# A graph attention stack of three layers: z1 and the probabilities turned by VectorE blocks and DMA instead of TensorE

## The chip, the cores and the metric

The kernel runs on one core of a Trainium2 chip. The metric is the device time of one execution in microseconds. One execution of each kernel was taken by the hardware profiler; its page and its trace are what this document reads.

## The reference

64 graphs of 128 nodes with 256 features go through three layers of graph attention and an MLP, each followed by a layer norm with learned scale and shift; the input is added at the end and normalised once more. Cut to what matters:

```python
x = node_features                       # 64 x 128 x 256
for l in range(3):
    si = x @ attn_w[l, :d]
    sj = x @ attn_w[l, d:]
    scores = si[:, :, None] + sj[:, None, :] + attn_b[l]
    scores = jnp.where(scores >= 0, scores, 0.2 * scores)
    scores = jnp.where(mask, scores, -jnp.inf)
    attn = jax.nn.softmax(scores, axis=-1)
    agg = jnp.einsum('bij,bjd->bid', attn, x)
    h = layernorm(x + agg, g1[l], beta1[l])
    ff = gelu(h @ W1[l] + b1[l]) @ W2[l] + b2[l]    # 256 -> 1024 -> 256
    x = layernorm(h + ff, g2[l], beta2[l])
y = layernorm_plain(node_features + x)
```

## The kernel before

Everything is fp32, and each product is made of three products of split operands (hi x hi, hi x lo, lo x hi). A unit u is four graphs in one layer: 16 groups by 3 layers give 48 units, and step t works on several units at once: the MLP of unit t, the mixing of unit t+1, the scores of unit t+2, the dots of unit t+3, the second norm of unit t-1, and in the last layer the output of units t-2 and t-3. X (all features) stays in SBUF. Each engine's program is written out by hand as start(), step(t, ...) and finish(); run_steps (line 250) calls them for every engine with the same flags, and semaphores tie the engines together. Within an engine the order is the one that step() lists.

TensorE's step (1068): two blocks of the first multiplication (first_product, 1015, 6 matmuls of 512 columns per block of 128 hidden features, into one of three PSUM banks ps_hid), the mixing of unit t+1 (mix_neighbours, 992), six more blocks, spread_scores (974: sj, one number per node, is spread over 128 partitions by four transposes into ps_scores), the second multiplication of graphs 0 and 1 (second_product, 1036), transpose_z (1004, eight transposes into ps_mix), graph 2, transpose_probs (984, four transposes into ps_scores), graph 3.

ScalarE's step (671): gelu (625) on the eight blocks, each an activation in PSUM and a copy to act_hi; then x_high, normalise1 (z1 of unit t+1, 600), softmax_numerators (576), h_high (613: scale and shift of the norm on ps_mix, then the copy ht_hi), pt_high (587), normalise2 (608).

VectorE's step (898): add_mlp (824), then act_low (816) of the eight blocks with other work between them: statistics2, add_mix (774: the mix divided by the row sums, plus X, to res1), compare (725), statistics1, the aggregations; then masked_scores (739), x_low, leaky_minimum (747), invert_sums (755), token_dots (703), h_low (809), pt_low (767). A block of the first multiplication may start once act_low has emptied its bank.

GpSimd's step (536): scale_residual (500) and shift_residual (508) make q = z1 * g1 + (beta1 + b2); offsets (422); scales1 and scales2 (457, the reciprocal standard deviations); normalise3 (479, last layer); scale_x and shift_x (282, 287), which are products and sums over 1024 columns.

SyncE's step (374) issues the adjacency load of unit t+3 (load_adj, 306), in the two first layers the stores of the next layer's split weights (store_piece, 323) and their loads (load_parts, 334), and in the last layer the load of the input and the store of the output.

Of the kernel before, what the change touches and what calls it, by code (L numbers as in the profile page):

```python
# [18 lines left out]
def gnn_layers_resnorm_kernel(nc, x, adj, attn_w, attn_b, W1, b1, W2, b2, g1, beta1, g2, beta2, y_dram):  # L19
# [24 lines left out]
    GD = G * D  # L44
    assert N == P and T == 512 and NG == 16 and KD == 2 and KF == 8

    with ExitStack() as ctx:
# [20 lines left out]
        w2_parts = nc.dram_tensor("w2_parts", [L - 1, 2, KF * D // T, P, T], F32, kind="Internal").ap()  # L68

# [22 lines left out]
        neg_sj = sb("neg_sj", [P, G])  # L92
        neg_scores = sb("neg_scores", [P, T])
# [3 lines left out]
        row_inv = sb("row_inv", [P, G])  # L97
        pt_hi = sb("pt_hi", [P, T], F32R)
# [4 lines left out]
        res1 = sb("res1", [P, GD])  # L103
# [4 lines left out]
        q = sb("q", [P, GD])  # L108
        ht_hi = sb("ht_hi", [P, KD, T], F32R)
        ht_lo = sb("ht_lo", [P, KD, T], F32R)  # L110
# [8 lines left out]

        x_input = w2_raw[:, 0:G, :].rearrange("p b d -> p (b d)")  # L120
# [8 lines left out]
        ps_hid = [psum(f"ps_hid{i}", [P, T]) for i in range(3)]  # L129
        ps_scores = psum("ps_scores", [P, T])  # L130
# [12 lines left out]
        ident_done = sem("ident_done")  # L143
        w1_split = sem("w1_split")
# [10 lines left out]
        neg_si_done = sem("neg_si_done")  # L155
        blocked_done = sem("blocked_done")
# [6 lines left out]
        row_inv_done = sem("row_inv_done")  # L163
        pt_mm = sem("pt_mm")
        pt_hi_done = sem("pt_hi_done")
# [4 lines left out]
        res1_done = sem("res1_done")  # L170
# [3 lines left out]
        z1_done = sem("z1_done")  # L174
        q_step = sem("q_step")
        zt_mm = sem("zt_mm")
        ht_step = sem("ht_step")
        ht_hi_done = sem("ht_hi_done")
        ht_lo_done = sem("ht_lo_done")
# [39 lines left out]

        def row(params, u):  # L220

            return params[:, bass.ds(layer(u), 1), :].rearrange("p o d -> p (o d)")
# [27 lines left out]
        def run_steps(eng, start, step, finish):  # L250

            start()
            step(0, close=False, raw=1)
# [12 lines left out]
            with eng.Fori(LAST + 3, U - 3) as t:  # L272
                step(t, out=True, write=True)
            step(U - 3, out=True, write=True, dots=False)
            step(U - 2, out=True, write=True, dots=False, scores=False)
            step(U - 1, out=True, write=True, before_last=True, dots=False, scores=False, mix=False)
# [24 lines left out]
        def _(sp):  # L301
# [72 lines left out]
            def step(t, dots=True, scores=True, mix=True, mlp=True, close=True, out=False, write=False,  # L374
# [3 lines left out]
                if piece is not None:  # L378
                    store_piece(*piece)
# [5 lines left out]
                if dots:  # L385
                    load_adj(t + 3)
# [736 lines left out]
```

## Time and profile before

| | |
|---|---|
| median of 3 runs | 1297.09 us (1296.25 to 1297.32) |
| profiled execution | 1296.4 us, span 1294.6 us |
| TensorE (PE) | 1241.7 us busy, 96% |
| VectorE (DVE) | 1011.7 us busy, 78% |
| ScalarE (ACT) | 1068.2 us busy, 83% |
| GpSimd (POOL) | 841.1 us busy, 65% |
| bytes moved | 64.25 MB by 69814 packets |

The span runs from the first to the last instruction. Busy time counts an engine's instructions only; what bounds the kernel is read from the chain of work that ended last, and what a step costs from the time between the same pieces of two steps. SP (SyncE) has no busy time, it issues transfers; a transfer's row gives the time from its issue to its landing.

### The profile page before, as it was taken

Reading aid. Unit: us, or ns where it says so; the run is one execution under the profiler, and the core shown is the slowest. Engines: PE = TensorE matmul, PEld = TensorE weight load, DVE = VectorE, ACT = ScalarE, POOL = GpSimd, SP = SyncE. Lnnn points to the kernel's source line nnn. Section 1 sums busy time; section 2 is a strip of 40 time slices with the busy share of each in tenths; the row PEclk is TensorE's granted clock in tenths of the full one; section 3 lists DMA queues with packets and bytes.
Section 4 is the critical chain, followed back from the end, with each engine's and each line's share of the span. In section 5 each row is a group of like instructions: output and inputs, shape, how many; then the busy total and the mean of one; then the engine's idle time right before and its main releaser. Section 6 shows DMA issues by size and latency. Waiting matters only on the chain.

```text
span 1294.6 us, 28014 instructions
## 1 busy us (share of the span) xinstructions
PE 1241.7 (96%) x8256; PEld 1135.8 (88%) x8256; DVE 1011.7 (78%) x2794; ACT 1068.2 (83%) x1917; POOL 841.1 (65%) x940
## 2 busy tenths in 40 slices
PE   1799999999999999999999999999999999999993
PEld 1799999999989998999899989998999999999983
DVE  5677877787777777877877777778898899889766
ACT  1788888888888888888888888888888888888871
POOL 3547666766566556666675656565677777777766
PEclk9799999999999999999999999999999999999997
DMA  8800100010000231100100000030111111111111
GB/s 230 278 26 25 49 25 25 27 31 9 8 8 16 74 139 40 35 24 26 41 32 9 8 16 8 9 132 24 41 42 41 65 57 41 41 65 57 50 49 65
DMA packets 69814, 64.25 MB, mean 50 GB/s; under 512 B 7169, under 2 KB 60161, under 8 KB 69761
## 3 DMA queue, kind: packets, MB, share of 16 engines
q1 hardware_dynamic: 63008, 59.52, 14.1%
q10 hardware_dynamic: 6752, 4.08, 1.1%
q8 instruction: 26, 0.43, 0.1%
q14 instruction: 28, 0.22, 0.1%
HBM read 46.81 MB, written 16.78 MB: 49 GB/s over the span
## 4 chain that ended last, share of the span: by engine, by line
PE 95%; ACTq 1%; POOL 1%; DVE 1%; ACT 1%; issue 0%; DMA 0%; POOLq 0%; DVEq 0%; SPq 0%
PE ps_hid L1029 28%; PE ps_mlp L1055 14%; PE ps_mlp L1050 14%; PE ps_mlp L1051 14%; PE ps_hid L1033 14%; PE ps_mix L970 5%; PE ps_mix L1011 3%; PE ps_scores L989 2%; PE ps_scores L980 2%; ACTq L644 1%; POOL w_raw L485 0%; POOL scratch L467 0%; DMA out_dram<-w_raw 0%; DVE stats L792 0%; DVE dot_junk L717 0%
## 5 line engine op out<-in xcount | busy, mean ns | idle before, releaser
L1050 PE MATMUL ps_mlp<-w_hi,act_hi 128*128 128x256 f32 x1536 | 384.2, 289 | 0.0
L1051 PE MATMUL ps_mlp<-w_lo,act_hi 128*128 128x256 f32 x1536 | 372.4, 281 | 0.0
L821 DVE TENSOR_TENSOR act_lo<-ps_hid,act_hi 128x512 fp32r<-128x512 f32 x384 | 258.2, 683 | 139.8 <-ACT act_hi L633 136.2
L630 ACT ACTIVATE ps_hid<-ps_hid,b_cols 128x512 f32<-128x512 f32 x384 | 254.2, 662 | 114.7 <-PE ps_hid L1033 88.2
L1051 PEld LDWEIGHTS ps_mlp<-w_lo,act_hi 128*128 128x128 f32 x1536 | 289.6, 189 | 0.1
L1050 PEld LDWEIGHTS ps_mlp<-w_hi,act_hi 128*128 128x128 f32 x1536 | 289.2, 188 | 0.1
L1029 PE MATMUL ps_hid<-ht_hi,w_hi 128*128 128x512 f32 x768 | 241.9, 396 | 1.9 <-ACT ht_hi L623 1.9
L1029 PE MATMUL ps_hid<-ht_hi,w_lo 128*128 128x512 f32 x768 | 242.0, 396 | 0.0
L1033 PE MATMUL ps_hid<-ht_lo,w_hi 128*128 128x512 f32 x768 | 240.4, 394 | 0.0
L633 ACT ACTIVATE act_hi<-ps_hid 128x512 fp32r<-128x512 f32 x384 | 230.2, 600 | 12.1
L285 POOL TENSOR_TENSOR X<-X,g_rows 128x1024 f32 (+1 forms) x46 | 110.6, 2404 | 193.9 <-ACT X L597 193.9
L1055 PE MATMUL ps_mlp<-w_hi,act_lo 128*128 128x256 f32 x1536 | 213.9, 282 | 0.0
L1055 PEld LDWEIGHTS ps_mlp<-w_hi,act_lo 128*128 128x128 f32 x1536 | 195.6, 188 | 0.0
L1033 PEld LDWEIGHTS ps_hid<-ht_lo,w_hi 128*128 128x128 f32 x768 | 145.2, 189 | 34.3
L1029 PEld LDWEIGHTS ps_hid<-ht_hi,w_lo 128*128 128x128 f32 x768 | 145.3, 189 | 34.0
L1029 PEld LDWEIGHTS ps_hid<-ht_hi,w_hi 128*128 128x128 f32 x768 | 138.7, 189 | 27.2 <-issue 2.2
L467 POOL TENSOR_TENSOR scratch<-scratch,minus_half 128x4 f32<-128x4 f32 x112 | 147.1, 1314 | 9.3
L427 POOL TENSOR_SCALAR offset<-offset,neg_si 128x128 f32<-128x128 f32 x192 | 71.9, 375 | 124.6 <-DVE offset L735 110.9
L792 DVE BATCH_NORM_STATS2 stats<-res 128x6 f32<-128x256 f32 x384 | 133.9, 410 | 0.0
L505 POOL TENSOR_TENSOR q<-z,g_rows 128x1024 f32<-128x1024 f32 x48 | 115.5, 2407 | 10.4 <-DVE res L831 10.4
L512 POOL TENSOR_TENSOR q<-q,c_rows 128x1024 f32<-128x1024 f32 x48 | 118.3, 2464 | 0.0
L290 POOL TENSOR_TENSOR X<-X,beta_rows 128x1024 f32 (+1 forms) x46 | 110.5, 2403 | 7.7 <-POOL X L285 6.9
(71 smaller groups left out, 2000.8 us busy)
## 6 DMA issues: line engine op xcount, KB each, us to landing
adj_in<-in_adj_dram SPq DMA_DIRECT2D x47, 256.0 KB, 2.8
w_raw<-in_x_dram SPq DMA_DIRECT2D x15, 512.0 KB, 3.4
out_dram<-w_raw SPq DMA_DIRECT2D x15, 512.0 KB, 3.3
X<-in_x_dram SPq DMA_DIRECT2D x1, 6144.0 KB, 24.9
w_raw<-in_L_gnn_W_dram SPq DMA_DIRECT2D x4, 1024.0 KB, 11.8
w_parts<-piece_hi SPq DMA_DIRECT2D x16, 256.0 KB, 2.1
w_parts<-w_raw SPq DMA_DIRECT2D x16, 256.0 KB, 2.1
w_raw<-in_L_gnn_W_dram ACTq DMA_DIRECT2D x2, 1024.0 KB, 10.1
```

The costliest lines, as they stand in the source:

```text
L467: pool.tensor_tensor(rstd, var, minus_half[:, :], ALU.pow).then_inc(norm_step, 1)
L505: pool.tensor_tensor(by_graph(q[:, :]), by_graph(z1[:, :]), rows4(g1_rows, u), ALU.mult).then_inc(q_step, 1)
L512: pool.tensor_tensor(by_graph(q[:, :]), by_graph(q[:, :]), rows4(c1_rows, u), ALU.add).then_inc(q_step, 1)
L630: act.activation(ps_hid[c % 3][:, :], ps_hid[c % 3][:, :], ACT.Gelu, bias=col(b1_cols, u, c)).then_inc(gelu_done, 1)
L633: act.activation(act_hi[:, c, :], ps_hid[c % 3][:, :], ACT.Copy).then_inc(act_hi_done, 1)
L792: dve.bn_stats(stats[:, b, :], src(b)).then_inc(stats_done, 1)
L821: dve.tensor_tensor(act_lo[:, c, :], ps_hid[c % 3][:, :], act_hi[:, c, :].bitcast(F32), ALU.subtract).then_inc(act_lo_done, 1)
L1029: pe.matmul(dst, w[:, k, cols], ht_hi[:, k, :], start=(n + k == 0), stop=False)
L1033: last = pe.matmul(dst, w1_hi[:, k, cols], ht_lo[:, k, :], start=False, stop=(k == KD - 1))
L1050: pe.matmul(dst, act_hi[:, c, tok], w2_hi[:, c, :], start=(c == 0), stop=False)
L1051: pe.matmul(dst, act_hi[:, c, tok], w2_lo[:, c, :], start=False, stop=False)
L1055: last = pe.matmul(dst, act_lo[:, c, tok], w2_hi[:, c, :], start=False, stop=(c == KF - 1))
```

## The change

The 16 transposes of a step on TensorE go away. Four things take their place, and the pipeline gets one step deeper (the mix of unit t+2, the scores of unit t+3, the dots of unit t+4 in step t).

- sj: VectorE's token_dots writes it per node as before; SyncE stores it to DRAM turned, as 4 x 128 single numbers, and loads it back as one row spread to all partitions (sj_rows). masked_scores reads sj_rows in SBUF.
- The probabilities: VectorE divides them by the row sums and adds the identity (walk), so that the mix gives x + agg in PSUM and add_mix and res1 go away. VectorE then turns each 32 x 32 block (p_blocks), SyncE stores 256 KB to DRAM and loads it back in four transfers that put the blocks in their places (pt_raw). The high part is made by GpSimd, the low part by VectorE.
- z1: normalise1 and statistics1 read ps_mix in PSUM; VectorE turns the blocks (z_blocks), SyncE stores 512 KB and loads it back in four transfers (zt_raw); ScalarE and VectorE make the high and low part.
- The scale and shift of the first norm are folded into W1 and b1 (scale_w1 on GpSimd, fold_beta1 on TensorE in the head), so h_high's two scalings go away. The residual q is written into X.

ps_scores becomes the fourth bank of ps_hid; only the head uses it for transposes. The core of the diff, steps cut to what is moved:

```diff
-        ps_hid = [psum(f"ps_hid{i}", [P, T]) for i in range(3)]
-        ps_scores = psum("ps_scores", [P, T])
+        ps_hid = [psum(f"ps_hid{i}", [P, T]) for i in range(4)]
+        ps_scores = ps_hid[3]
...
+            def spread_sj(u):
+                sp.wait_ge(dots_done, 2 * G * u + 2 * G)
+                sp.dma_start(sj_parts.rearrange("b i -> i b"), neg_sj[:, :]).then_inc(sj_stored, 16)
+                sp.wait_ge(sj_stored, 16 * u)
+                sp.wait_ge(neg_scores_done, u)
+                sp.dma_start(sj_rows[:, :], sj_parts.rearrange("(o b) i -> o (b i)", o=1).broadcast_to([P, T])
+                             ).then_inc(sj_in, 16)
+                hold(sp, sj_in, 16 * u)
+            def turn_p(u):
+                hold(sp, p_blocks_done, u - 1)
+                sp.dma_start(p_parts, neg_scores[:, :]).then_inc(p_stored, 16)
+                hold(sp, p_stored, 16 * (u - 1))
+                hold(sp, pt_done, u)
+                quarters = p_parts.rearrange("(a s) (c n) -> c s a n", a=C, c=C)
+                for c in range(C):
+                    sp.dma_start(pt_raw[c * Q:(c + 1) * Q, :, :], quarters[c]).then_inc(pt_in, 16)
+                hold(sp, pt_in, 16 * C * (u - 1))
+            def store_z(u):
+                sp.wait_ge(z1_blocks_done, u)
+                sp.dma_start(z_parts, z1_blocks[:, :]).then_inc(z1_stored, 16)
+            def load_z(u):
+                sp.wait_ge(z1_stored, 16 * u)
+                sp.wait_ge(zt_lo_done, u)
+                quarters = z_parts.rearrange("(a s) (c n) -> c s a n", a=C, c=C)
+                for c in range(C):
+                    sp.dma_start(zt_raw[c * Q:(c + 1) * Q, :, :, :].rearrange("p a n r -> p a (n r)"),
+                                 quarters[c]).then_inc(zt_in, 16)
+                hold(sp, zt_in, 16 * C * u)
...
             # SyncE, step(t), after the transfers of the last layer's input and output
                 if dots:
-                    load_adj(t + 3)
+                    load_adj(t + 4)
+                if piece is not None:
+                    store_piece(*piece)
+                if scores:
+                    turn_p(t + 3)
+                if mix:
+                    store_z(t + 2)
+                    load_z(t + 2)
+                if dots:
+                    hold(sp, adj_landed, 16 * t + 64)
+                    spread_sj(t + 4)
...
             # GpSimd, step(t)
-                if mlp:
-                    scale_residual(t)
-                if piece is not None:
-                    split_piece(*piece)
-                if scores:
-                    offsets(t + 2)
-                if mix:
-                    scales1(t + 1)
-                if close:
-                    scales2(t - 1)
-                if mlp:
-                    shift_residual(t)
+                if mix:
+                    pt_high(t + 2)
+                if close:
+                    scales2(t - 1)
+                if scores:
+                    offsets(t + 3)
+                if ahead:
+                    residual(t + 1)
+                if piece is not None:
+                    split_piece(*piece)
                 if out:
                     normalise3(t - 2)
+                if mix:
+                    scales1(t + 2)
                 if close and update and not before_last:
                     scale_x(pool, t - 1)
                     shift_x(pool, t - 1)
...
             # ScalarE, step(t), behind the eight gelu
                 if scores:
-                    x_high(t + 2)
-                if mix:
-                    normalise1(t + 1)
-                if scores:
-                    softmax_numerators(t + 2)
-                if mix:
-                    h_high(t + 1)
-                if scores:
-                    pt_high(t + 2)
+                    softmax_numerators(t + 3)
+                    x_high(t + 3)
+                if ahead:
+                    z_high(t + 1)
                 if close and update:
                     normalise2(t - 1)
+                if mix:
+                    normalise1(t + 2)
...
+            def walk(u):
                 dve.wait_ge(prob_done, G * u + G)
+                need(dve, walk_done, G * u)
                 dve.reciprocal(row_inv[:, :], row_sum[:, :]).then_inc(row_inv_done, 1)
+                dve.wait_ge(row_inv_done, u + 1)
+                for b in range(G):
+                    tok = slice(b * N, (b + 1) * N)
+                    dve.scalar_tensor_tensor(prob[:, tok], prob[:, tok], row_inv[:, b:b + 1], ident[:, :], ALU.mult,
+                                             ALU.add).then_inc(walk_done, 1)
+            def p_blocks(u):
+                dve.wait_ge(walk_done, G * u + G)
+                dve.transpose(neg_scores[:, :].rearrange("p (c b r) -> p c b r", c=C, b=G),
+                              prob[:, :].rearrange("p (b c s) -> p c b s", b=G, c=C)).then_inc(p_blocks_done, 1)
...
             # VectorE, step(t), the new order
                 if close:
                     add_mlp(t - 1)
                 low(0)
+                if close:
+                    statistics2(t - 1)
                 low(1)
                 if close:
                     aggregate2(t - 1)
+                if mix:
+                    pt_low(t + 2)
+                low(2)
+                if scores:
+                    compare(t + 3)
+                low(3)
+                low(4)
+                if scores:
+                    masked_scores(t + 3)
+                low(5)
+                if scores:
+                    leaky_minimum(t + 3)
+                low(6)
+                low(7)
+                if mix:
+                    statistics1(t + 2)
+                    aggregate1(t + 2)
                 if out:
                     add_input(t - 2)
+                    statistics3(t - 2)
+                    aggregate3(t - 2)
+                if scores:
+                    walk(t + 3)
+                    p_blocks(t + 3)
+                if ahead:
+                    z_low(t + 1)
+                if scores:
+                    x_low(t + 3)
+                if dots:
+                    token_dots(t + 4, 0)
+                if mix:
+                    z_blocks(t + 2)
+                if dots:
+                    token_dots(t + 4, 1)
...
             # TensorE, step(t)
                 if mlp:
-                    first_product(t, 0, first_of)
-                    first_product(t, 1, first_of)
-                if mix:
-                    mix_neighbours(t + 1)
-                if mlp:
-                    for c in range(2, KF):
-                        first_product(t, c, first_of)
-                if scores:
-                    spread_scores(t + 2)
+                    for c in range(KF):
+                        first_product(t, c, first_of)
+                if mix:
+                    mix_neighbours(t + 2)
                 if mlp:
                     second_product(t, 0, first_of)
                     second_product(t, 1)
-                if mix:
-                    transpose_z(t + 1)
                 if mlp:
                     second_product(t, 2)
-                if scores:
-                    transpose_probs(t + 2)
-                if mlp:
                     second_product(t, 3)
```

In the head, SyncE also takes over the parameter and weight loads that ScalarE issued, loads W1 of the other two layers into X's last groups for the folding, and brings X in by four pieces; ScalarE issues the largest of them (4 MB).

## Rows read from the trace of the kernel before

**Rows 1.** The page, busy time of each engine (share of the span) and instructions

```profile
PE 1241.7 (96%) x8256; PEld 1135.8 (88%) x8256; DVE 1011.7 (78%) x2794; ACT 1068.2 (83%) x1917; POOL 841.1 (65%) x940
```

**Rows 2.** Chain that ended last, in order of time: start us, us, what

```profile
46.78 1.43 PE ps_mix L970 x12
...
1229.90 1.43 PE ps_mix L970 x12
```

**Rows 3.** The same chain, shares of the span by line

```profile
by line: PE ps_hid L1029 27.8%; PE ps_mlp L1055 14.1%; PE ps_mlp L1050 14.1%; PE ps_mlp L1051 14.1%; PE ps_hid L1033 13.8%; PE ps_mix L970 5.2%; PE ps_mix L1011 3.3%; PE ps_scores L989 1.6%; PE ps_scores L980 1.6%; ACTq L644 0.9%; issue 0.4
```

**Rows 4.** Busy time by stretch, five steps each: middle layer, last layer

```profile
175.39:304.00 128.61, 128.61 (x862) 117.81 (x862) 99.36 (x275) 111.59 (x201) 83.92 (x89) 1.00 0.08 27
...
1024.14:1152.75 128.61, 128.61 (x862) 117.81 (x862) 114.72 (x320) 111.58 (x201) 97.99 (x121) 1.00 0.16 51
```

**Rows 5.** Instruction groups by form, VectorE: busy us, mean ns of one, idle before

```profile
L821 DVE TENSOR_TENSOR act_lo<-ps_hid,act_hi 128x512 fp32r<-128x512 f32 x384 | 258.2, 683 | 139.8 <-ACT act_hi L633 136.2
L792 DVE BATCH_NORM_STATS2 stats<-res 128x6 f32<-128x256 f32 x384 | 133.9, 410 | 0.0
L782 DVE SCALAR_TENSOR_TENSOR res<-ps_mix,row_inv,X 128x256 f32<-128x256 f32 x192 | 83.1, 475 | 0.0
L813 DVE TENSOR_TENSOR ht_lo<-ps_mix,ht_hi 128x1024 fp32r<-128x1024 f32 x48 | 58.3, 1214 | 12.4 <-ACT ht_hi L623 12.4
L800 DVE BATCH_NORM_AGGREGATE moments<-stats 128x2 f32<-128x6 f32 x448 | 36.3, 151 | 0.9
L750 DVE SCALAR_TENSOR_TENSOR neg_scores<-neg_scores 128x512 f32<-128x512 f32 x48 | 33.8, 704 | 0.1
```

**Rows 6.** The same view, GpSimd

```profile
L505 POOL TENSOR_TENSOR q<-z,g_rows 128x1024 f32<-128x1024 f32 x48 | 115.5, 2407 | 10.4 <-DVE res L831 10.4
L427 POOL TENSOR_SCALAR offset<-offset,neg_si 128x128 f32<-128x128 f32 x192 | 71.9, 375 | 124.6 <-DVE offset L735 110.9
```

**Rows 7.** In order of time: start us, us, engine, line (three short stretches)

```profile
43.14 2.39 POOL L505 TENSOR_TENSOR q<-z,g_rows 128x1024 f32<-128x1024 f32 x1
...
43.49 2.31 DVE L717 SCALAR_TENSOR_TENSOR dot_junk<-X,wi_rows 128x256 f32<-128x256 f32 x1
...
342.08 1.23 DVE L765 TENSOR_TENSOR x_lo<-X,x_hi 128x1024 fp32r<-128x1024 f32 x1
...
1064.61 2.38 POOL L512 TENSOR_TENSOR q<-q,c_rows 128x1024 f32<-128x1024 f32 x1
...
1065.99 2.08 DVE L765 TENSOR_TENSOR x_lo<-X,x_hi 128x1024 fp32r<-128x1024 f32 x1
```

**Rows 8.** In order of time, a step of the last layer

```profile
1061.83 2.07 ACT L597 ACTIVATE z<-res,scratch 128x256 f32<-128x256 f32 x4
...
1068.58 0.25 POOL L464 TENSOR_SCALAR scratch<-moments 128x4 f32<-128x4 f32 x1 [1.60 <-DVE moments L800]
...
1071.08 2.20 POOL L485 TENSOR_SCALAR w_raw<-w_raw,scratch 128x256 f32<-128x256 f32 x4 [0.22 <-POOL scratch L469]
```

**Rows 9.** DMA issues: transfer, queue, count, KB each, median us to landing

```profile
adj_in<-in_adj_dram SPq DMA_DIRECT2D x47, 256.0 KB, 2.8
...
out_dram<-w_raw SPq DMA_DIRECT2D x15, 512.0 KB, 3.3
...
w_parts<-piece_hi SPq DMA_DIRECT2D x16, 256.0 KB, 2.1
...
wi_rows<-in_L_gnn_attn_w_dram SPq DMA_DIRECT2D x1, 256.0 KB, 4.5
...
g_cols<-in_L_gnn_g_dram ACTq DMA_DIRECT2D x2, 1.5 KB, 4.7
```

**Rows 10.** SyncE in order of time: how long one issue takes, back to back

```profile
443.68 0.46 SPq L340 DMA_DIRECT2D w_lo<-w_parts  x1
```

**Rows 11.** The chain again: the first product of step 0

```profile
41.80 2.04 PE ps_hid L1029 x4
```

**Rows 12.** The page: GB/s moved, in 40 equal slices of the span

```profile
GB/s 230 278 26 25 49 25 25 27 31 9 8 8 16 74 139 40 35 24 26 41 32 9 8 16 8 9 132 24 41 42 41 65 57 41 41 65 57 50 49 65
```

More of the change, by code:

```diff
@@ L258, in run_steps @@
             start()
-            step(0, close=False, raw=1)
+            step(0, close=False, raw=1, head=True)
             for l in range(L - 1):
@@ L665, in start, with step @@
                 softmax_numerators(1)
-                act.wait_ge(cols_in, 16 * N_COLS)
-                h_high(0)
-                pt_high(1)
+                z_high(0)
+                first_pt_high(1)
+                softmax_numerators(2)
                 load_table(ACT.Gelu)
-            def step(t, dots=True, scores=True, mix=True, mlp=True, close=True, out=False, write=False,
-                     piece=None, last_of=None, first_of=None, raw=None, update=True, before_last=False):
+            def step(t, dots=True, scores=True, mix=True, mlp=True, ahead=True, close=True, out=False, write=False,
+                     piece=None, last_of=None, first_of=None, raw=None, update=True, before_last=False, head=False):
                 if mlp:
@@ L881, in start, with step @@
                 x_low(0)
-                invert_sums(0)
+                walk(0)
+                compare(1)
                 pt_low(0)
                 token_dots(1)
-                compare(1)
-                add_mix(0, 0)
-                add_mix(0, 1)
                 statistics1(0)
                 aggregate1(0)
+                fold_b1()
                 masked_scores(1)
                 leaky_minimum(1)
+                compare(2)
                 x_low(1)
-                h_low(0)
-                invert_sums(1)
+                token_dots(2)
+                walk(1)
+                z_low(0)
                 pt_low(1)
-                token_dots(2)
-            def step(t, dots=True, scores=True, mix=True, mlp=True, close=True, out=False, write=False,
-                     piece=None, last_of=None, first_of=None, raw=None, update=True, before_last=False):
+                masked_scores(2)
+                leaky_minimum(2)
+                walk(2)
+                p_blocks(2)
+                token_dots(3)
+            def step(t, dots=True, scores=True, mix=True, mlp=True, ahead=True, close=True, out=False, write=False,
+                     piece=None, last_of=None, first_of=None, raw=None, update=True, before_last=False, head=False):
                 def low(c):
```

421 lines of the change are left out of this document (256 added, 165 removed).

## Prediction

> **What bounds the kernel now.** I read the busy times first, then the chain of work that ended last, then one step in order of time. TensorE is busy 96% of the span, VectorE 78%, ScalarE 83%, GpSimd 65% [rows 1]. The chain is TensorE's own queue: its pieces repeat every (1229.90 - 46.78) / 46 = 25.72 us, one step per group of four graphs, so nothing but TensorE's work sets the pace [rows 2]. Summed by line, the chain holds 3.3% for the transposes of z1 (line 1011), 1.6% for those of the probabilities (989) and 1.6% for spreading sj (980) [rows 3]. That is 6.5% of 1294.6 us = 84 us, or 1.75 us in each of 48 steps. The other engines have room but not much: in five steps of the middle layer (128.6 us) VectorE works 99.4 us, 19.9 per step, and in five of the last layer 114.7, 22.9 per step [rows 4].
>
> **What the change takes away.** All 16 transposes of a step leave TensorE: 25.72 - 1.75 = 23.97 us is what its queue alone would then need. VectorE loses the four additions of line 782 (4 x 0.475 = 1.9 us) and the low part of h (1.21, rows 5), but gets a low part of z of the same size (1.2). ScalarE loses two scalings and one copy per step. Taken alone this is a gain of 48 x 1.75 = 84 us.
>
> **What it adds on VectorE.** Per step: the walk (a reciprocal and four 128-column operations; the nearest row is the 256-column one of line 782 at 0.475, so 0.24 to 0.475 each; I take the half, with the reciprocal 1.1 in all, to 1.9), the block transposes of the probabilities (512 columns; nearest rows 0.68 to 0.70 [rows 5]; 0.7, bounds 0.6 to 1.4) and those of z1 (1024 columns, 1.2 like line 813, bounds 1.1 to 2.4). Against the 1.9 taken away, VectorE goes from 19.9 to about 21 us in the middle layers and from 22.9 to about 24 in the last one. That still fits, so busy time is not the problem. Waits are.
>
> **The chain through SyncE.** All three new round trips through DRAM stand in SyncE's one queue, in a fixed order, each with a blocking wait for its landing: probabilities out, probabilities in, z1 out, z1 in, sj out, sj in. The last landing (sj of unit t+4) is what masked_scores in the next step waits for, and behind that wait VectorE's queue holds three act_low, without which TensorE cannot end the second multiplication. And masked_scores leads back to the first of the six. This is a loop, and its length is a floor for the step.
>
> VectorE's part, by mean durations [rows 5]: masked scores 0.68, three act_low 2.05, leaky and minimum 0.70 + 0.69, statistics 4 x 0.41 = 1.64, aggregation 4 x 0.15 = 0.6: 6.36; walk 1.1, blocks 0.7; sum 8.2. Instructions overlap a little, so 8.0.
>
> SyncE's part. Probabilities out, 256 KB: 2.1 [rows 9]. In, as four transfers: three issues of 0.46 [rows 10] and then at least a small landing of 2.1 gives 3.4, bounds 2.6 to 4.5. z1 out, 512 KB: 3.3 (bounds 2.1 to 3.4). z1 in, four transfers: 3.5, bounds 2.6 to 4.5. sj out is 512 single elements of 4 bytes: no such store is in the trace. Below it stands the 256 KB store at 2.1, above it the load of 384 such elements at 4.7 in the crowded head [rows 9]; I take 3.5. sj in, one row spread to 128 partitions, 256 KB: between 2.1 and 4.5 (the same kind of load in the head, wi_rows), nearest to the uncrowded 2.8 of the adjacency; 2.5. Six handovers of 0.1. (The adjacency load and, in the last layer, the input and output transfers stand ahead of the six in that queue and wait for work done earlier in the step; they fall into the time before the blocks are ready.) Sum 2.1 + 3.4 + 3.3 + 3.5 + 3.5 + 2.5 + 0.6 = 18.9; bounds 14.2 and 24.
>
> Loop 8.0 + 18.9 = 26.9 us, against 23.97 of TensorE and 25.72 before. (Bounds 22 to 33.) The Trainium skill, "DMA: Bandwidth & Descriptors", section "Anatomy of one DMA", puts a transfer at about 2.0 us plus its bytes at 436 GB/s; by that the six would take some 16 us and the loop some 25. The trace's 256 KB store at 2.1 is below that rule, its 512 KB store at 3.3 about on it [rows 9].
>
> **The lock between VectorE and GpSimd.** The trace shows that a VectorE instruction with two inputs in SBUF waits out a large GpSimd instruction: a dot product issued at 43.49, while the product of line 505 runs from 43.14 for 2.39 us, takes 2.31 instead of 0.42. A low part of x issued at 1065.99 ends 1.08 us after the GpSimd addition that began at 1064.61; the same instruction with GpSimd idle takes 1.23 [rows 7]. The change turns three instructions with a PSUM input (masked scores, low parts of the probabilities and of z) into ones with two SBUF inputs and adds the walk. The Trainium skill says the same in "SBUF — State Buffer", section "Who interferes with whom": the second to issue is fully blocked; the trace agrees.
>
> Here is what that costs. After the blocks of the probabilities (8.0 after masked scores began) VectorE does low z, low x and four dots (1.2 + 1.2 + 1.4: 11.8), then the blocks of z1 (13.0). GpSimd scales X of the previous unit in that time (2.4 us, as line 505 [rows 6]), which holds the second four dots until about 14.2; they end at 16.0. The next step's instructions up to compare are 6.5 us (two additions, three act_low, statistics, aggregation, low probabilities, compare): 22.5 to 23. Offsets 4 x 0.375 = 1.5, and the residual, two products of 2.4, which GpSimd issues right behind the offsets while masked scores still waits for their semaphore: 29.4. So if the residual wins the port each time the loop is 29.4; if never, 26.9. I take the middle, 28.1 us per step, for the two first layers: 34 steps x (28.1 - 25.72) = +81 us.
>
> **The last layer.** There add_input (1.2), statistics (1.64) and aggregation (0.6) stand ahead of the walk, and on GpSimd the output's normalisation stands ahead of the scales that z1 needs: 6.36 + 3.4 = 9.8, scales 2.5 and four products 2.2, again scales 2.5 (1068.58 to 1071.08, then 2.20 [rows 8]), ScalarE's four normalisations 2.07 [rows 8], blocks of z1 1.2: 20.3; behind it z1 out and in and sj out and in, 3.3 + 3.5 + 3.5 + 2.5 + 0.5 = 13.3. That is 33.6; with overlaps 33. Ten steps x (33 - 25.72) = +73 us. (With the low ends of the transfers, 29.)
>
> **Head and end.** The first product starts at 41.8 now [rows 11]. After the change the first DMA'd sj waits in SyncE's queue behind some 8.7 MB of loads, beside 4 MB on ScalarE's queue; the head moved 230 to 278 GB/s [rows 12], so it lands at about 45, and scores, softmax and the first turned z follow it: first product near 52. Step 0 then has the second unit's scores and the first trip of the probabilities in series on VectorE before its first act_low. Together +18 us, bounds +8 and +30. The folding of the norm's scale and shift into the weights (two products of some 1 us on GpSimd per layer, 48 tiny multiplications) hides under this head and under the waits above; uncovered it is 10 us at most. The fourth PSUM bank lets TensorE run one block further ahead, worth something only where TensorE is the bound. The last three steps have no loop: about -4.
>
> **The sum,** on the profiled execution's 1296.4 us (the median of the runs is 1297.1): 1296.4 + 18 + 81 + 73 - 4 = 1464 us.
>
> **Rivals.**
> - TensorE stays the bound (faster). The point where this decides: the loop under 23.97, that is, transfers at their low ends (8.0 + 14.2 = 22.2) and GpSimd's products never in VectorE's way. Then 34 x 1.75 = -60 in the first layers; the last layer's order on GpSimd still makes 29 (+33); head +8, end -5: 1272 us. For it: the 2.1 us stores. Against it: four-fold loads, 4-byte elements, and the blocked rows [rows 7]. Chance 0.11.
> - The SyncE loop without the lock: 26.9, +40 instead of +81: 1423 us; with middling-short transfers (25.7 to 26) down to 1380. Chance 0.24.
> - The lock at its worst: GpSimd's two products on X get the port between VectorE's single dots, so both (4.8 us) stand ahead of the blocks of z1, which come 4 to 5 us later and everything behind them with it: 32 per step, 35.5 in the last layer: 1296.4 + 18 + 214 + 98 - 4 = 1622 us. For it: GpSimd's waiting instruction has only to be next when a dot ends. Chance 0.18.
> - About even, a loop of 25 with the last layer at 30: 1300 to 1340. Chance 0.07.
>
> **How the numbers follow.** The forecast (1430 to 1520) has 0.40. The range leaves out the faster case and half of the even one below, and a little of the worst above: 1325 to 1630. A run can tell some 0.2% (2.6 us) from no change: faster 0.11, within 0.02, slower 0.87.
>
> **What would show it.** In the changed kernel's profile TensorE's busy share falls below 90%, with waits on act_low (second multiplication, low part) and none of its transposes in the steps. VectorE's masked scores wait for the landing of sj_rows, or take over 2 us where 0.68 would do beside GpSimd's residual. SyncE's time in order shows the six transfers back to back with 18 to 20 us from the first issue to the last landing. The step is longer in the last layer. If instead the chain that ended last is TensorE throughout at 24 us per step, the loop was costed wrongly, most likely the 4-byte store or the loads in four parts.

## The result and the profile after

The changed kernel takes 1980.74 us (median of 4 runs, 1979.82 to 1983.20) against 1296.99 us before: 1.528 times as long, 95% interval 1.525 to 1.530. Its profiled execution takes 1979.91 us, with a span of 1978.0. It is slower, as forecast, but by 684 us and not by 168: the time lies above the whole range.

The page of the changed kernel: busy times, then the chain that ended last, by engine and by line. They answer to [rows 1, 3].

```profile
PE 1379.9 (70%) x7604; PEld 1192.8 (60%) x7604; DVE 1234.9 (62%) x2888; ACT 960.0 (49%) x1773; POOL 959.1 (48%) x992
...
DMA 49%; DVE 23%; issue 11%; POOL 4%; ACT 4%; SPq 3%; PE 3%; DVEq 1%; ACTq 1%; POOLq 0%
DMA sj_parts<-neg_sj 23%; DMA sj_rows<-sj_parts 11%; DMA zt_raw<-z_parts 7%; DMA z_parts<-z_blocks 6%; DVE dot_junk L829 6%; SPq L398 3%; DVE z_blocks L940 3%; DVE act_lo L965 2%; DVE x_lo L891 2%; DVE stats L919 2%; DVE prob L884 2%; ACT L
```

No engine is busy more than 70% of the span. TensorE was nearly the whole chain before; now it holds 3% of it and transfers hold 49%. One kind of transfer, the store of 2 KB of s_j, is 23% of the span, some 450 us. TensorE's busy time rises although it has fewer instructions: its mean granted clock was 0.84 in this execution and 0.99 before. At 3% of the chain its own pace sets little.

Where the 683 us of span went can be read from one instruction that both kernels have in every step, ScalarE's first GELU on the first multiplication. Its rows in order of time (start us, us), steps 1, 35 and 45; first the kernel before, then the changed one. (The masked scores wouldn't do for this cut: the pipeline is one step deeper, so the changed kernel does those of a unit one step earlier.)

```profile
71.14 0.66 ACT L630 ACTIVATE ps_hid<-ps_hid,b_cols 128x512 f32<-128x512 f32 x1 [1.97 <-PE ps_hid L1033]
...
945.70 0.66 ACT L630 ACTIVATE ps_hid<-ps_hid,b_cols 128x512 f32<-128x512 f32 x1 [0.25 <-PE ps_hid L1033]
...
1202.82 0.66 ACT L630 ACTIVATE ps_hid<-ps_hid,b_cols 128x512 f32<-128x512 f32 x1 [0.17 <-PE ps_hid L1033]
```

```profile
127.92 0.64 ACT L739 ACTIVATE ps_hid<-ps_hid,b_cols 128x512 f32<-128x512 f32 x1
...
1459.37 0.64 ACT L739 ACTIVATE ps_hid<-ps_hid,b_cols 128x512 f32<-128x512 f32 x1
...
1890.70 0.64 ACT L739 ACTIVATE ps_hid<-ps_hid,b_cols 128x512 f32<-128x512 f32 x1
```

| stretch | before | after | difference | forecast |
|---|---|---|---|---|
| head and step 0 | 71.1 | 127.9 | +56.8 | +18 |
| 34 steps, 1 to 34 | 874.6 | 1331.5 | +456.9 (39.2 per step) | +81 (28.1) |
| 10 steps of the last layer, 35 to 44 | 257.1 | 431.3 | +174.2 (43.1 per step) | +73 (33) |
| last three steps and end | 91.8 | 87.3 | -4.4 | -4 |

So most of the miss is in the length of the step: 376 us of 516 in the 34 steps, 101 in the last layer, 39 in the head. One step of the middle layer follows, as the chain has it (start us, us, what), from one s_j store to the next.

```profile
838.73 8.91 DMA sj_parts<-neg_sj
847.65 5.47 DMA sj_rows<-sj_parts
...
853.42 0.07 DVE neg_scores L865
...
860.57 0.57 DVE neg_scores L896
...
869.74 1.17 DVE z_blocks L940
870.93 2.57 DMA z_parts<-z_blocks
...
874.81 2.85 DMA zt_raw<-z_parts
878.01 11.40 DMA sj_parts<-neg_sj
889.43 3.32 DMA sj_rows<-sj_parts
```

It is the forecast loop but for the probabilities' trip, in whose place VectorE's way to the blocks of z1 stands. The links: s_j out 8.91, s_j in 5.47, 0.3 to the masked scores, 7.9 to the end of the blocks of the probabilities (853.42 to 861.29), 9.6 to the end of the blocks of z1, z1 out 2.6, z1 in with its issues 4.5; sum 39.3. The medians of the six transfers (count, KB each, us to landing), for [rows 9]:

```profile
z_parts<-z_blocks SPq DMA_DIRECT2D x47, 512.0 KB, 2.6
zt_raw<-z_parts SPq DMA_DIRECT2D x188, 128.0 KB, 2.8
...
sj_rows<-sj_parts SPq DMA_DIRECT2D x47, 256.0 KB, 5.1
p_parts<-neg_scores SPq DMA_DIRECT2D x46, 256.0 KB, 2.0
pt_raw<-p_parts SPq DMA_DIRECT2D x184, 64.0 KB, 2.0
...
sj_parts<-neg_sj SPq DMA_DIRECT2D x47, 2.0 KB, 8.9
```

The smallest transfer is the longest. The waits of the changed kernel (us in total, times, longest) name the same place, and behind it the second multiplication:

```profile
DVE neg_scores L865 <- DMA sj_rows<-sj_parts: 558.5, 47, 13.6
...
PE ps_mlp L1218 <- DVE act_lo L965: 389.9, 88, 9.7
```

The 9.6 us ahead of the blocks of z1 have their cause in what GpSimd does at that time; VectorE, then GpSimd, in order of time, for [rows 7]:

```profile
863.45 2.61 DVE L829 SCALAR_TENSOR_TENSOR dot_junk<-X,wi_rows 128x256 f32<-128x256 f32 x1
865.99 2.65 DVE L829 SCALAR_TENSOR_TENSOR dot_junk<-X,wi_rows 128x256 f32<-128x256 f32 x1
...
863.34 2.44 POOL L301 TENSOR_TENSOR X<-X,g_rows 128x1024 f32 x1 [0.89 <-ACT X L701]
...
865.97 2.39 POOL L306 TENSOR_TENSOR X<-X,beta_rows 128x1024 f32 x1 [0.19 <-POOL X L301]
```

Two dots of 0.42 us take 2.61 and 2.65, each as long as the GpSimd product beside it. The second product waits only for the first, and starts 0.02 us ahead of the second dot. The probabilities' own trip is issued at 861.38, and the issues of its loads end at 865.4; at most 2.0 us later it is over, before the blocks of z1 are ready at 870.9, so it costs nothing here.

Theory A, from here on: the step is this sum; the s_j store is its largest part. Theory L: the lock between GpSimd's two products and the dots is worth 4 to 5 us of it.

### The profile page after: what moved, and what is told of

Same layout as the page of the kernel before. It is cut to its first block, busy times and chain, and to the rows that moved or that the text cites. A ratio compares the mean times of both kernels' runs of the same rounds, so it can differ in the third digit from the quotient of the medians.

```text
span 1978.0 us, 27486 instructions
## 1 busy us (share of the span) xinstructions
PE 1379.9 (70%) x7604; PEld 1192.8 (60%) x7604; DVE 1234.9 (62%) x2888; ACT 960.0 (49%) x1773; POOL 959.1 (48%) x992
## 4 chain that ended last, share of the span: by engine, by line
DMA 49%; DVE 23%; issue 11%; POOL 4%; ACT 4%; SPq 3%; PE 3%; DVEq 1%; ACTq 1%; POOLq 0%
DMA sj_parts<-neg_sj 23%; DMA sj_rows<-sj_parts 11%; DMA zt_raw<-z_parts 7%; DMA z_parts<-z_blocks 6%; DVE dot_junk L829 6%; SPq L398 3%; DVE z_blocks L940 3%; DVE act_lo L965 2%; DVE x_lo L891 2%; DVE stats L919 2%; DVE prob L884 2%; ACT L687 2%; POOL w_raw L583 2%; DVE neg_scores L871 1%; POOL scratch L565 1%
## 5 line engine op out<-in xcount | busy, mean ns | idle before, releaser
L1218 PE MATMUL ps_mlp<-w_hi,act_lo 128*128 128x256 f32 x1536 | 288.8, 320 | 390.6 <-DVE act_lo L965 389.9
L1192 PE MATMUL ps_hid<-zt_hi,w_hi 128*128 128x512 f32 x768 | 266.1, 429 | 116.4 <-DVE act_lo L965 110.8
L1192 PE MATMUL ps_hid<-zt_hi,w_lo 128*128 128x512 f32 x768 | 254.2, 414 | 0.0
L1196 PE MATMUL ps_hid<-zt_lo,w_hi 128*128 128x512 f32 x768 | 253.0, 412 | 0.0
L1192 PEld LDWEIGHTS ps_hid<-zt_hi,w_hi 128*128 128x128 f32 x768 | 139.6, 198 | 182.4 <-DVE act_lo L965 151.3
L829 DVE SCALAR_TENSOR_TENSOR dot_junk<-X,wi_rows 128x256 f32<-128x256 f32 (+1 forms) x192 | 231.3, 1257 | 6.6 <-DMA bias_attn<-in_L_gnn_attn_b_dram 6.6
L1192 PEld LDWEIGHTS ps_hid<-zt_hi,w_lo 128*128 128x128 f32 x768 | 151.6, 197 | 40.3
L1196 PEld LDWEIGHTS ps_hid<-zt_lo,w_hi 128*128 128x128 f32 x768 | 150.3, 196 | 40.1
L701 ACT ACTIVATE z<-ps_mix,scratch 128x256 f32<-128x256 f32 x192 | 91.9, 558 | 125.2 <-POOL scratch L567 125.2
L687 ACT ACTIVATE prob<-neg_scores,neg_max 128x128 f32<-128x128 f32 x192 | 74.7, 390 | 118.4 <-DVE neg_max L874 113.9
```

Source lines behind the costliest of these rows:

```text
L687: act.activation(prob[:, b * N:(b + 1) * N], neg_scores[:, b * N:(b + 1) * N], ACT.Exp, bias=neg_max[:, b:b + 1], scale=-1.0, accum_out=ro ...
L701: act.activation(dst(b), src(b), ACT.Identity, bias=scratch[:, 3, b:b + 1], scale=scratch[:, 1, b:b + 1]).then_inc(done, 1)
L829: dve.scalar_tensor_tensor(dot_junk[:, n % 2, :], xb(u, b), -1.0, row(weights, u), ALU.mult, ALU.mult, accum_out=dot[:, b:b + 1]).then_inc ...
L1192: pe.matmul(dst, w[:, k, cols], moving(zt_hi, k), start=(n + k == 0), stop=False)
L1196: last = pe.matmul(dst, w1_hi[:, k, cols], moving(zt_lo, k), start=False, stop=(k == KD - 1))
L1218: last = pe.matmul(dst, act_lo[:, c, tok], w2_hi[:, c, :], start=False, stop=(c == KF - 1))
```

## The experiments

**The s_j store.** Same bytes, as 128 runs of 16 bytes where the change has 512 pieces of 4 bytes; the masked scores read the row with a stride.

```diff
-        sj_parts = nc.dram_tensor("sj_parts", [G, N], ...)
+        sj_parts = nc.dram_tensor("sj_parts", [N, G], ...)
-                sp.dma_start(sj_parts.rearrange("b i -> i b"), neg_sj[:, :])
+                sp.dma_start(sj_parts, neg_sj[:, :])
```

> The changed kernel with one edit: sj lies in DRAM as 128 runs of 16 bytes (node by node) instead of 512 single numbers of 4 bytes; the load keeps its 2 KB row, and masked_scores reads it with a stride. Theory A (SyncE's loop sets the step, and the 8.9 us of the sj store are its 512 elements): the store falls to 2 to 2.5 us, the middle step from 39.1 to about 32.6, the time from 1981 to about 1690 us. Rival B (the store's 8.9 us are a round trip to DRAM that no form of it shortens): store 8 to 9 us, time within 20 us of 1981. Rival C (VectorE and GpSimd set the step by themselves, the store only fills their wait): the store falls, the step stays above 37.

1688.88 us, 1.305 times before (1.301 to 1.308). DMA issues of this run:

```profile
sj_rows<-sj_parts SPq DMA_DIRECT2D x47, 256.0 KB, 3.9
...
sj_parts<-neg_sj SPq DMA_DIRECT2D x47, 2.0 KB, 1.4
```

The store falls from 8.9 to 1.4 and the load behind it from 5.1 to 3.9; most middle steps take 32.3 us, as theory A has it. 292 us of the 684 were the form of one 2 KB store.

**No s_j through DRAM.** TensorE spreads it again with four transposes, as in the kernel before, into a bank of its own (ps_hid back to three).

```diff
-        ps_hid = [... for i in range(4)]; ps_scores = ps_hid[3]
+        ps_hid = [... for i in range(3)]; ps_scores = psum("ps_scores", [P, T])
-                    spread_sj(t + 4)              # SyncE
+                            spread_scores(t + 3)  # TensorE, in the first multiplication
```

> The changed kernel with sj spread by TensorE again, as before the change (four transposes a step into a bank of their own, so the first multiplication has three banks again); probabilities and z1 still go through DRAM. Theory A: 14 us of transfers and the wait of masked_scores for them are gone; with the port shared by VectorE and GpSimd (the lock) what is left is the loop of VectorE and GpSimd, 29 to 32 us a step in the middle layer: 1500 to 1600 us. Rival C (VectorE and GpSimd already need 37 us or more): over 1850 us. Rival D (no lock: TensorE bounds again): 25 us a step, about 1330 us.

1555.11 us, 1.201 times before (1.198 to 1.205); 29.3 us in most middle steps. The s_j trip was worth 426 us (net of the four transposes that come back), and still a step is 3.6 us longer than before. The two dots take 2.62 and 2.65 here too.

**The lock.** GpSimd's two products on X wait until the blocks of z1 are written.

```diff
                 if close and update and not before_last:
+                    if mix:
+                        pool.wait_ge(z1_blocks_done, t + 2)
                     scale_x(pool, t - 1)
```

> The changed kernel with one edit: GpSimd begins its two products on X of the unit before only when VectorE's blocks of z1 are done. Theory L (in the changed kernel these two, 2.4 us each, stand between VectorE's single dots and hold up the blocks of z1): blocks of z1 end 12.5 to 13.5 us after masked scores begin instead of 17.5, and everything behind them on SyncE comes earlier: middle step 39.1 to about 34.9, time about 1790 to 1830 us. Rival M (blocks of z1 wait for ScalarE's z1 anyway): they end no earlier than 16, time over 1940 us.

1822.89 us, 1.408 times before (1.404 to 1.412), 158 us less than the change. VectorE in order of time:

```profile
735.25 0.69 DVE L867 TENSOR_TENSOR neg_scores<-sj_rows,offset 128x512 f32<-128x512 f32 x1 [7.37 <-DMA sj_rows<-sj_parts]
...
747.16 1.25 DVE L942 STREAM_TRANSPOSE z_blocks<-z 128x1024 f32<-128x1024 f32 x1
```

The blocks of z1 end 13.2 us after the masked scores began, and not 17.5. Now the queue waits for the probabilities instead, so that their trip is on the path again (chain of this run, in order of time):

```profile
747.27 1.97 DMA pt_raw<-p_parts
```

It lands 14.0 us after the masked scores began, so 3.5 of the 4.3 us count on the path. The middle step falls by 4.3 us in the mean (39.2 to 34.9), theory L; what the rest of that is, the run doesn't separate.

**What the s_j load costs.** It reads 128 different rows of W1 and no longer one row spread to all partitions; the store stays.

```diff
-                sp.dma_start(sj_rows[:, :], sj_parts.rearrange(...).broadcast_to([P, T])
+                sp.dma_start(sj_rows[:, :], W1[0, 0:P, 0:T]).then_inc(sj_in, 16)
```

> The changed kernel with one edit: the second sj transfer reads 128 different rows of 2 KB (of W1) instead of one row 128 times; the scores get other numbers in sj's place, all sizes and waits stay. Theory N (5.1 us because all 128 reads go to the same 2 KB): the load falls to 2.1 to 2.8, the middle step by 2.5 to 3, time about 1850 to 1870 us. Rival O (5.1 us is what a 256 KB load costs at this place in the queue): stays at 5, time within 15 us of 1981.

1899.81 us, 1.467 times before (1.463 to 1.472): neither. The load takes 4.1 and the store 8.2. The form of the row explains part only. The next run goes on from here.

**Where the pieces land.** As that, with the 512 pieces of 4 bytes 512 bytes apart.

```diff
-        sj_parts = nc.dram_tensor("sj_parts", [G, N], ...)
+        sj_parts = nc.dram_tensor("sj_parts", [N, G, N], ...)
-                sp.dma_start(sj_parts.rearrange("b i -> i b"), neg_sj[:, :])
+                sp.dma_start(sj_parts[:, :, 0:1].rearrange("i b o -> i (b o)"), neg_sj[:, :])
```

> As the run whose s_j load reads 128 rows of W1 (1900, store 8.2 us, load 4.1; the scores again get other numbers in s_j's place), and the store of s_j still has 512 pieces of 4 bytes, but each now lands 512 bytes from the next in DRAM, where in the change neighbours lie 4 bytes apart. Theory P (a piece has its price, wherever it lands): store 7.5 to 9, 1885 to 1915. Rival K (pieces that land side by side hold each other up): store at most 4, as in the run with 128 runs of 16 bytes (1.4), so at least 4 us less on 47 steps, 1690 to 1730.

1673.69 us, 1.293 times before (1.289 to 1.297). DMA issues of this run:

```profile
sj_rows<-in_L_gnn_W_dram SPq DMA_DIRECT2D x47, 256.0 KB, 2.6
...
sj_parts<-neg_sj SPq DMA_DIRECT2D x47, 2.0 KB, 2.1
```

The same 512 pieces take 2.1 us when they lie apart and 8.2 to 8.9 side by side: rival K. The unchanged load falls from 4.1 to 2.6 behind the shorter store. Of the load's 5.1, 2.6 is what 128 rows take; one row spread to all takes 3.9 behind the store in runs; the rest goes with the slow store. The split between store and load is not sharp: in the steps shown above they take 8.91 and 5.47, then 11.40 and 3.32, and over all 47 steps the two together take 14.3 in the mean. In the run with 16-byte runs, too, the load takes 3.3 to 3.5 behind the stores of 2 us or more, but for the first. The Trainium skill, "DMA: Bandwidth & Descriptors", section "Specifications", says that a transfer under 512 bytes is done by reading, changing and writing back. The slow neighbours agree with that, but it doesn't set the price alone: the 16-byte runs (1.4 us) and the pieces that lie apart (2.1 us) are under 512 bytes as well. The runs are both fewer and larger than the pieces; which of the two spares them, and why small neighbours hinder each other, no run shows.

**The lock without the s_j trip, two ways.** With s_j by TensorE, first the same wait for the blocks of z1; then the two products moved a whole step later, behind all dots of that step, so that they run beside VectorE's work for the next multiplication.

> As the run with the s_j terms spread by TensorE (1555), and GpSimd's two products scale_x and shift_x of a step wait until VectorE has written the blocks of z1. Theory L (in the loop without the s_j transfers, too, VectorE's dots are split by GpSimd's two products, 2.4 us each): the same delay alone took 158 us off the kernel with the change, so 1380 to 1420 and blocks of z1 ended 13 us after the masked scores. Rival S (the loop without the s_j transfers is bound elsewhere, by TensorE's own order or by the residual sums that the late products then push into the next step): 1500 or more.

1566.19 us, 1.210 times before (1.205 to 1.214): no gain, and in rival S's range. Most middle steps take 28.9 us for 29.3, those of the last layer 37.9 for 35.5. Its chain in a middle step, in order of time:

```profile
741.03 2.63 DVE dot_junk L824 x3
...
745.25 0.69 DVE act_lo L957
745.99 1.57 PE ps_hid L1183 x4
```

The products now hold the second four dots, right behind the blocks of z1, and act_low behind them, for which TensorE waits. With the s_j trip in the loop, z1's own trip lay beside that hold and the delay paid; here act_low is next, and the delay only moves the collision.

```diff
                 if mix:
                     pt_high(t + 2)
+                if close and update ...:
+                    pool.wait_ge(dots_done, 2 * G * (t + 4))
+                    scale_x(pool, t - 2)
+                    shift_x(pool, t - 2)
...
-                if close and update and not before_last:
-                    scale_x(pool, t - 1)
-                    shift_x(pool, t - 1)
```

> As the run with the s_j terms spread by TensorE (1555), and scale_x and shift_x are moved a step later on GpSimd, behind the dots of that step, so that they lie beside VectorE's act_lo and statistics. Theory L: as much as the delay by a wait or more, 1340 to 1420. Rival S: 1500 or more, since another wait ends last then. Rival C (the products collide with VectorE's work at the new place as well and hold back act_lo, for which TensorE waits): 1430 to 1500.

1403.42 us, 1.084 times before (1.081 to 1.088). In the middle layers the chain is TensorE's queue again; pieces of it, in order of time, for [rows 2]:

```profile
713.52 0.95 PE ps_hid L1183 x4
...
763.29 0.95 PE ps_hid L1183 x4
```

These are two steps, 24.9 us each, as in most middle steps (25.5 in the mean of the 34), below the 25.72 of the kernel before: theory L. VectorE's act_low takes 0.67 to 0.69 us beside the two products, as long as without them. The rival with TensorE as the bound exists, once s_j and the lock are out of the way. By the cut of the table above, what is left of the loss is in the last layer (+82 us, 34 per step) and the head (+36).

**Only z1 by DMA.** The probabilities turned by TensorE again as well; alone, and with the shifted products.

```diff
-                    turn_p(t + 3)              # SyncE
-                    pt_high(t + 2)             # GpSimd; also p_blocks and the place of pt_low on VectorE
+                    transpose_probs(t + 3)     # TensorE, ahead of graph 3 of the second multiplication
+                    first_pt_high(t + 3)       # ScalarE
```

> As the run with the s_j terms spread by TensorE (1555), and the probabilities too are turned by TensorE as in the kernel before; only z1 still goes through VectorE's blocks and DMA. Theory A (the loop is a sum of the transfers on it): the probabilities' way out and back, 2.0 + 2.6 us and what VectorE spends on the blocks, leaves the loop, some 5 us of 29.8, less what the turn by TensorE takes (2 to 3): 27 to 28 us per step, 1420 to 1480. Rival B (TensorE's transposes and their waits cost as much as the transfers): 1530 to 1580.

> Both edits together: only z1 by blocks and DMA, and scale_x and shift_x a step later. Theory A with L: some 3 us per step under the run with only z1 by DMA, 1290 to 1380, with TensorE's own work the next bound. Rival S: within 30 us of the run with only z1 by DMA, because another wait ends last.

1538.12 us (1.188, 1.185 to 1.192) and 1404.20 us (1.085, 1.081 to 1.089). Theory A's 1420 to 1480 fails: 1538 lies in rival B's range, and 1404 between those of the second expectation. The probabilities' trip is not a term of the sum, since it lies beside the held dots; taking it away gives 17 us with the lock, and nothing where TensorE sets the pace.

**The last layer.** With s_j by TensorE and the products shifted, a step of the last layer in order of time: GpSimd, then ScalarE, then TensorE.

```profile
1067.35 3.84 POOL L579 TENSOR_SCALAR w_raw<-w_raw,scratch 128x256 f32<-128x256 f32 x4 [0.22 <-POOL scratch L563]
1071.28 0.24 POOL L558 TENSOR_SCALAR scratch<-moments 128x4 f32<-128x4 f32 x1
...
1073.35 1.93 ACT L699 ACTIVATE z<-ps_mix,scratch 128x256 f32<-128x256 f32 x4 [8.63 <-POOL scratch L563]
...
1080.20 1.22 PE L1183 MATMUL ps_hid<-zt_hi,w_hi 128*128 128x512 f32 x2 [6.52 <-DVE act_lo L957]
```

The scales of z1 (1071.28) stand on GpSimd behind the scaling of the output, and ScalarE waits 8.63 us for them. First the two change places on GpSimd; then VectorE's sum and statistics of the output go behind its dots as well.

```diff
-                if out:
-                    normalise3(t - 2)
                 if mix:
                     scales1(t + 2)
+                if out:
+                    normalise3(t - 2)
```

> As the run with the s_j terms by TensorE and the two products shifted (1403; its middle layers take 24.8 us per step, its last layer 34.1). In the last layer GpSimd now takes the norm of z1 ahead of the normalisation of the output. Theory Z (in the last layer z1 waits for GpSimd, which stands first at VectorE's statistics of the output and then spends 3.84 us on scaling it: z1 at 1073.35, its moments ready at 1060.5): z1 comes as soon as ScalarE is through with X, at about 1064.7, and the blocks go out right behind VectorE's first dots, at about 1071 instead of 1076.5: 5.5 us less on 10 to 12 steps, 1335 to 1350. Rival W (the last layer is bound by the output's way through GpSimd and SyncE instead): 1390 or more.

> As that, and VectorE's sum and statistics of the output go to the end of its step, behind the blocks of z1 and the dots. Theory Z: a further 3.3 us less on the way to the blocks of z1, so that the last layer too goes at TensorE's pace or close to it, 25 to 27 us per step, 1285 to 1320: at or below the kernel before (1294). Rival W (the output then comes too late for the next load of the input, which goes to the same buffer): the last layer stays above 30, 1350 or more.

The first: 1342.22 us (1.037, 1.034 to 1.039), 28.8 per step in the last layer: theory Z. The second: 1390.72 us (1.073, 1.072 to 1.075), 33.0 per step: rival W by the time, but not for its reason, since VectorE's sum of the output waits for no load in that step. Its GpSimd shows another:

```profile
1069.14 0.24 POOL L558 TENSOR_SCALAR scratch<-moments 128x4 f32<-128x4 f32 x1 [8.60 <-DVE moments L919]
```

GpSimd now waits 8.60 us for the output's statistics, and the products on X and the offsets of the next scores queue up behind.

**The forecast loop itself.** All three trips by DMA, s_j in 16-byte runs, the products shifted as above: the store of s_j and the lock mended, the load of s_j as it was.

> All three transposes by DMA as in the change, with the s_j terms stored in runs of 16 bytes (1689 alone) and scale_x and shift_x a step later. This is the loop that was forecast, with a cheap store and no lock between the dots: forecast 28.1 per step in the middle layers with 3.5 for the s_j store (measured 1.4 in runs) and 2.5 for the load (measured 3.9). Theory A plus L: 32.3 less the 4.5 of the lock, 27.5 to 28.5 per step, 34 in the last layer, 1480 to 1530. Rival S (another wait ends last without the lock): 1600 or more.

1581.68 us, 1.221 times before (1.219 to 1.224). The chain, in order of time:

```profile
815.24 2.03 DMA p_parts<-neg_scores
...
820.88 3.33 DMA z_parts<-z_blocks
...
825.53 2.90 DMA zt_raw<-z_parts
828.77 2.21 DMA sj_parts<-neg_sj
831.00 3.27 DMA sj_rows<-sj_parts
```

The six transfers stand back to back, 19.0 us from 815.24 to 834.27, where 18.9 was forecast. The time lies between the two ranges. Most middle steps take 28.4 to 30.6 us, 29.8 in the mean, and those of the last layer 37: theory A in kind, but 1.3 to 2.3 us per step above what was expected of this run, and 3 in the last layer. The masked scores (1.77 us in the median for 0.69) and the leaky product behind them (2.22 for 0.68) now run beside GpSimd's residual, 2.6 us together. In the change itself the leaky product takes 0.68: the wait for s_j outlasts the residual.

## Why the prediction was wrong in size

- **The loop**: that its length sets the step was right, and VectorE's part of it was (7.9 for 8.0). Of its six transfers the probabilities' out and in are not on the path in the change, since they lie beside the held dots; without the lock (the runs at 1823 and 1582) all six stand in series. The run with the forecast loop takes 1582 us, near the upper end of the range and 118 above the 1464: 57 of that in the 34 steps, 38 in the last layer, 23 in the head.
- **s_j out** is the step that failed first. It was given 3.5 with 2.1 and 4.7 as bounds; it takes 8.9. Neither bounding row was a store of neighbouring 4-byte pieces: the one is a store of whole rows, the other a load. Spread out (2.1) or in runs (1.4) such a store stays at or under the lower bound; the one in the diff does not. By the rule cited in the prediction (the Trainium skill, "DMA: Bandwidth & Descriptors", "Anatomy of one DMA — SWDGE (gpsimd) path", for another path than SyncE's) 2 KB would take some 2.0 us; the measurement decides.
- **s_j in**, 2.5 with 4.5 as upper bound, takes 5.1 in the median. 2.5 is right for 128 different rows (2.6), but the load's source is one row, and it follows the slow store. wi_rows at 4.5 [rows 9], the same form, was the row nearest in kind; I took the one nearest in surroundings. Out and in together were given 6.0 and take 14.3 in the mean: +8.3 per step.
- **The lock.** The forecast let GpSimd hold the second four dots once, and half of the residual's price. What happens is the third rival's mechanism: both products get the port between single dots, blocks of z1 at 17.5. It needed only that a ready GpSimd instruction be next when a dot ends, as that rival says. Against the probabilities' trip, which would have ended at about 13.7 (14.0 in the run without the lock), that is 3.8 per step, less the 1.2 allowed for: +2.6. With s_j (+8.3) and z1's trip (7.1 for 6.8) that accounts for the 11.1 by which the middle step missed, within 0.1.
- **The last layer's** extra (43.1 - 39.2 = 3.9) was given 4.9 (33 - 28.1), for the reason that the trace of the changed kernel shows: in a step of the last layer ScalarE waits 8.96 us (until 1585.97) for the scales of z1, which stand on GpSimd behind the scaling of the output. The exchange of the two was tried only without the s_j trip (34 to 28.8 per step).
- **The head** was undersized: +57 for +18 with +30 as upper bound. Its chain, in order of time:

```profile
7.13 17.27 DMA b_cols<-in_L_gnn_b_dram
24.45 6.99 PE ps_hid L1166 x32
...
37.37 12.62 DMA sj_parts<-neg_sj
...
62.25 11.47 DMA sj_parts<-neg_sj
```

  The folding of the norm into the weights (24.45), held to be hidden, is on the chain behind a parameter load, and s_j trips of 18, 15 and 14 us follow in series. The first lands at 55.5, where the forecast had 45. The first product starts at 64.6, not near 52. With s_j in 16-byte runs the head is at +38, without any s_j trip at +36: some 20 us are the trips', the rest isn't separated. **The end** is as forecast, -4.4 for -4.
- **The rival with TensorE as the bound** is reachable by other edits only: 24.9 in most middle steps with s_j by TensorE and the products moved, and still 1342 us in the best run here, since the last layer (+30) and the head (+33) give back more than the middle layers win (-15). No version tried beats the kernel before.

## What to carry to other kernels

Price each new transfer by its pieces and where they land, not by its bytes: if no row of the trace shows the same form (direction, piece, spacing, one source row or many), the bound is open upwards. Before a trip through DRAM is put into a loop, add up the whole loop with every issue and wait in the queue; six short transfers are 19 us. A GpSimd product over two SBUF tiles that becomes ready beside a run of short VectorE instructions with two SBUF inputs took its full length out of that run here (2.4 us each); place it beside work that VectorE reads from PSUM, and look what it delays there. When a change makes a pipeline deeper, compare the two kernels at an instruction that stays in its step, or a step moves between head and end.

## What the runs showed of the hardware

- 512 stored pieces of 4 bytes, neighbours in DRAM: 8.9 us (8.2 where another source is loaded); 512 bytes apart: 2.1; 128 runs of 16 bytes side by side: 1.4. A load of 128 rows issued behind the slow store is longer, too (4.1 for 2.6), but not where the store took 9.6 us or more (2.5 to 3.0, but for the first step).
- A load of 256 KB from one row to 128 partitions takes 3.9 us in the median behind a short store (3.3 at the least), from 128 rows 2.6.
- A block transpose of 128x512 fp32 on VectorE takes 0.72 us, of 128x1024 1.23 to 1.25, as much as an ordinary pass.
- TensorE's clock falls behind long waits. Behind its wait of 6.52 us in the last layer two matmuls took 1.22 us (the run with s_j by TensorE and the products shifted); the same two in a middle step:

```profile
713.36 0.63 PE L1183 MATMUL ps_hid<-zt_hi,w_hi 128*128 128x512 f32 x2
```

  The windows of that run (span, busy time of PE, PEld, DVE, ACT, POOL, then the granted clock), one step of the last layer and two of the middle:

```profile
1054.00:1088.00 34.00, 27.48 (x161) 24.15 (x160) 25.01 (x67) 19.84 (x38) 21.69 (x26) 0.85 0.26 85
725.00:774.00 49.00, 49.00 (x319) 44.08 (x318) 44.71 (x114) 39.75 (x74) 32.42 (x35) 1.00 0.22 76
```

  The granted clock is 0.85 in the one and 1.00 in the other: part of the step runs at the lower of the two levels (1.2 for 2.4 GHz), so a loop of waits makes the work between them dearer as well.
